# The Fourier mode mix in 64x64 tiles, with weights that GpSimd lays out on a block diagonal

## The chip, the cores and the metric

The kernel runs on one core of a Trainium2 chip. The metric is the time of one execution on the device in microseconds (us). TensorE (PE, with its weight loads shown as PEld), VectorE (DVE), ScalarE (ACT), GpSimd (POOL) and the queue that issues most transfers (SP) each follow an instruction stream of their own and meet at semaphores.

## The reference

64 images of 64x64 pixels and 3 channels pass a Fourier layer stack, then a state-space block and a mixture of experts. The change is in the four Fourier layers of the first part:

```python
x = coords @ fc0_w + fc0_b                     # 64 images, 64x64 pixels, 32 channels
for sw, cw, cb in layers:                      # four layers
    x_ft = rfft2(x, norm="ortho")
    out = einsum("bixy,ioxy->boxy", x_ft[:, :, :20, :20], sw)   # 400 modes, 32x32 weights each
    x1 = irfft2(out placed in zeros, s=(64, 64), norm="ortho")
    x = gelu(x1 + einsum("bchw,oc->bohw", x, cw) + cb)
```

The einsum over `sw` is the mode mix: for each of 400 modes a 32x32 real matrix (input channel by output channel) is applied to the mode's real and imaginary parts of all 64 images, 128 columns.

## The kernel before

A layer has three parts. The **front** (a loop of 32 rounds, two images each) turns the mixed modes back into pixels: GpSimd cuts the modes of an image pair out of `modes` into `t_in` (`cut_modes`), TensorE turns them (`pe_turn_modes`), runs the inverse transform along width (`pe_inverse_w`), the 1x1 convolution (`pe_conv`) and the inverse transform along height (`pe_inverse_h`), and ScalarE applies gelu and stores the pixels to `xt_scratch`. The **back** (a loop of 17 rounds, four images each) loads the pixels again and transforms them forward into `modes`. Then comes the **mix**, which is not a loop: its 400 matmuls stand one by one in the program. Layers are numbered 0 to 3; the modes of layer 0 come from the lift at the start of the kernel, so the program runs mix 0, front 0, back 0, mix 1, front 1, back 1, mix 2, front 2, back 2, mix 3, front 3, the head and the tail.

A float32 matmul is two records on TensorE, each with a weight load of its own: the 400 matmuls of a mix are 800 records of PE and 800 of PEld in the profile.

The modes lie on 128 partitions in four groups of 32 channels (j = 0 to 3), with five steps k of 20 modes (m) each. `pe_mix` takes the 32x32 weights of a mode straight from `w_raw`, where a column step is 400 bytes long, and writes group j to the partitions of group (j + k) mod 4. So for each (k, m) there are four matmuls in 32x32 tiles of the array. Four modes m of one k, in all four groups, make a unit (one PSUM bank; 25 units in a mix), emptied by VectorE and ScalarE in turn (`mix_out`). Units of k = 0 to 3 are run four at a time, so that all sixteen 32x32 tiles have work; the five units of k = 4 come last, one by one, and use the four tiles of the diagonal only. Which partition group a mode lands on is undone later by the table `g_h2` of the inverse transform.

`load_weights(sp, l)` loads `w_raw` in four transfers on SP. In the program of SP it stands after the first load for the convolution of the layer before, and for l = 1 to 3 it waits for the whole mix that reads the old weights (`pe_c`). GpSimd has no work in the mix.

Of the kernel before, what the change touches and what calls it, by code (L numbers as in the profile page):

```python
# [30 lines left out]
def build_kernel(nc, t, out):  # L31
    with ExitStack() as ctx:
# [6 lines left out]
        def sem(name):  # L39
# [32 lines left out]
            "pe_c", "c_dve", "c_act",  # L72
# [178 lines left out]
        MIX = [(g, k, 4 * (g % 2) + k) for g in range(5) for k in range(4)]  # L251
        MIX += [(g, 4, (4 + g) % 8) for g in range(5)]
        NMIX = len(MIX)
        MIX_DVE, MIX_ACT = (NMIX + 1) // 2, NMIX // 2

        def load_weights(sp, l):
            if l >= 1:
                sp.wait_ge(s["pe_c"], NMIX * l)
            for j in range(4):
                sp.dma_start(w_raw[32 * j:32 * j + 32, :].rearrange("p (o m) -> p o m", o=CH),  # L260
                             t[f"sw{l}"][:, :, j * MODES:(j + 1) * MODES]).then_inc(s["raw_in"], 16)

        def pe_mix(pe, l):

            pe.wait_ge(s["raw_in"], 64 * (l + 1))
            if l:
                pe.wait_ge(s["e_dve"], E0 + BACK_STEPS * l)
                pe.wait_ge(s["e_act"], E0 + BACK_STEPS * l)
            else:
                pe.wait_ge(s["bias_scaled"], 3)  # L270
            for at in list(range(0, 20, 4)) + list(range(20, NMIX)):
                units = MIX[at:at + 4] if at < 20 else MIX[at:at + 1]
                for n in range(at, at + len(units)):
                    reuse = [m for m in range(n) if MIX[m][2] == MIX[n][2]]
                    if reuse:
                        m = reuse[-1]
                        pe.wait_ge(s["c_act"] if m % 2 else s["c_dve"],
                                   (MIX_ACT if m % 2 else MIX_DVE) * l + m // 2 + 1)
                for y in range(4):
                    for g, k, bank in units:  # L280
                        for j in range(4):
                            to, m = 32 * ((j + k) % 4), 4 * g + y
                            last = mm(pe, BANK[bank][to:to + 32, 128 * y:128 * y + 128],
                                      w_raw[32 * j:32 * j + 32, 20 * k + m:CH * MODES:MODES],
                                      modes[32 * j:32 * j + 32, 2560 * k + 128 * m:2560 * k + 128 * m + 128],
                                      start=True, stop=True)
                        if y == 3:
                            last.then_inc(s["pe_c"], 1)

        def mix_out(l, p):  # L290

            eng = nc.vector if p == 0 else nc.scalar
            for n in range(p, NMIX, 2):
                g, k, bank = MIX[n]
                eng.wait_ge(s["pe_c"], NMIX * l + n + 1)
                src, dst = BANK[bank], modes[:, 2560 * k + 512 * g:2560 * k + 512 * g + 512]
                if n == 0:
                    nc.vector.tensor_scalar(dst[:, 0:64], src[:, 0:64], layer_b[:, l:l + 1], None, ALU.add)
                    src, dst = src[:, 64:], dst[:, 64:]
                if p == 0:  # L300
                    nc.vector.tensor_copy(dst, src).then_inc(s["c_dve"], 1)
                else:
                    nc.scalar.copy(dst, src).then_inc(s["c_act"], 1)
# [925 lines left out]
        def _(pool):  # L1229
# [4 lines left out]
            pool.wait_ge(s["zeroed"], 4)  # L1234
            for l in range(4):
# [3 lines left out]
                cut_modes(pool, l, PAIRS, one(0, 2))  # L1239
            tail_pool(pool)  # L1240
# [91 lines left out]
def dft_tables():  # L1332
# [7 lines left out]
    for b in range(2):  # L1340
        rows = slice(64 * b, 64 * b + 64)
        for r, m in enumerate((co, -si)):
            for kx in range(KEPT):
                tab[rows, 128 + 20 * r + 4 * (kx % KXI) + kx // KXI] = m[:, kx]
            for kk in range(KXI):
                for j in range(4):
                    tab[64 * b + 32 * r + 4 * kk + j, 376:440] = m[:, KXI * ((j - kk) % 4) + kk]
# [61 lines left out]
```

## Time and profile before

| | |
|---|---|
| median of 3 runs | 2293.93 us (2293.74 to 2295.22) |
| the profiled execution's own time | 2291.11 us |
| its span, first to last instruction | 2288.9 us |
| PE busy | 1902.5 us (83%) |
| DVE, ACT, POOL busy | 1023.1 us, 982.4 us, 211.7 us |
| granted TensorE clock, mean | 0.944 of full speed |
| instruction transfers of the largest queue | 64 packets, 1.05 MB |

Busy time is the time in which an engine has an instruction running. "Issue" in a wait column means that the engine stood still and nothing that the profile shows held it.

### The profile page before, as it was taken

How to read it: one execution, taken by the hardware profiler on the slowest of the kernel's cores; microseconds unless marked ns; L12 is line 12 of the kernel's file. 1: busy time of each engine (PE TensorE's matmuls, PEld its weight loads, DVE VectorE, ACT ScalarE, POOL GpSimd, SP SyncE). 2: the span in 40 equal slices, each digit the busy share in tenths (PEclk: the TensorE clock that was granted, in tenths of full speed). 3: DMA queues.
4: the chain of work that ended last, by engine and by line, in shares of the span. 5: the costliest groups of instructions: out<-in, count | busy, mean ns of one | idle time of the engine just before them, and what ended most of it. 6: DMA issues, size and time to landing. Idle time of an engine off the chain costs nothing.

```text
span 2288.9 us, 181560 instructions
## 1 busy us (share of the span) xinstructions
PE 1902.5 (83%) x84742; PEld 1488.4 (65%) x84742; DVE 1023.1 (45%) x1454; ACT 982.4 (43%) x1837; POOL 211.7 (9%) x177
## 2 busy tenths in 40 slices
PE   6799999997999999969998999899976663667685
PEld 5577778996777789957777999677753331222232
DVE  3343334553343345533333454344320002999858
ACT  2344443442444434424444444344457773322232
POOL 0011100000111000001110000011110000343200
PEclk8799999997999999989999999899999997799897
DMA  5344454553777745537777454377764440000000
GB/s 122 83 158 154 155 211 163 218 202 86 283 285 287 302 166 217 202 97 286 289 289 298 184 206 179 114 292 291 286 267 165 165 165 15 0 0 0 0 1 18
DMA packets 96878, 395.01 MB, mean 173 GB/s; under 512 B 34147, under 2 KB 50852, under 8 KB 50980
## 3 DMA queue, kind: packets, MB, share of 16 engines
q1 hardware_dynamic: 78372, 259.65, 33.2%
q10 hardware_dynamic: 18432, 134.23, 14.3%
q8 instruction: 64, 1.05, 0.2%
q14 instruction: 10, 0.08, 0.0%
HBM read 255.43 MB, written 138.41 MB: 172 GB/s over the span
## 4 chain that ended last, share of the span: by engine, by line
PE 67%; DVE 16%; issue 12%; ACT 3%; SPq 1%; POOL 0%; DMA 0%; DVEq 0%; ACTq 0%; POOLq 0%
PE ps_p L120 31%; PE ps_q L120 20%; PE ps_q L482 5%; PE ps_q L332 5%; DVE z_buf L925 4%; DVE z_buf L364 4%; PE ps_p L482 4%; DVE px_buf L922 2%; SPq L701 1%; ACT px_buf L649 1%; DVE px_buf L986 1%; ACT g_b L649 1%; PE ps_p L799 1%; DVE px_buf L976 1%; PE ps_p L837 0%
## 5 line engine op out<-in xcount | busy, mean ns | idle before, releaser
L364 DVE COPY z_buf<-ps_q 128x512 f32<-128x512 f32 x384 | 248.0, 688 | 554.1 <-PE ps_q L120 554.1
L120 PE MATMUL ps_q<-tabs,yt 40*32 40x64 f32 x32768 | 356.9, 228 | 40.1 <-issue 21.0
L433 ACT ACTIVATE px_buf<-ps_p 128x512 f32<-128x512 f32 x512 | 264.3, 603 | 288.1 <-PE ps_p L120 288.1
L120 PEld LDWEIGHTS ps_q<-tabs,yt 40*32 40x32 f32 x32768 | 336.9, 106 | 56.9 <-issue 55.2
L120 PEld LDWEIGHTS ps_p<-tabs,z_buf 64*64 64x64 f32 x16384 | 271.4, 136 | 145.3 <-issue 145.3
L120 PE MATMUL ps_p<-tabs,z_buf 64*64 64x64 f32 x16384 | 302.9, 222 | 21.0 <-PE ps_p L120 20.9
L321 POOL COPY t_in<-modes 128x400 f32 (+1 forms) x132 | 121.9, 923 | 1555.9 <-PE ps_q L332 816.0
L364 ACT COPY z_buf<-ps_q 128x512 f32<-128x512 f32 x128 | 75.0, 586 | 193.0 <-PE ps_q L120 193.0
L120 PE MATMUL ps_p<-tabs,px_buf 64*64 64x40 f32 (+1 forms) x8928 | 147.6, 231 | 4.3 <-issue 4.3
L120 PE MATMUL ps_p<-z_buf,conv_w 32*32 32x512 f32 (+1 forms) x4096 | 150.2, 613 | 0.0
L120 PEld LDWEIGHTS ps_p<-tabs,px_buf 64*64 64x64 f32 (+1 forms) x8928 | 141.9, 141 | 6.2 <-issue 6.2
L341 DVE COPY yt<-ps_q 40x320 f32<-40x320 f32 x264 | 127.5, 483 | 37.7 <-PE ps_q L332 35.9
L341 ACT COPY yt<-ps_q 40x320 f32<-40x320 f32 x264 | 111.3, 422 | 54.8 <-PE ps_q L332 53.3
L120 PE MATMUL ps_q<-tabs,h_w 64*64 64x40 f32 x8160 | 129.8, 227 | 0.7 <-issue 0.7
L120 PEld LDWEIGHTS ps_q<-tabs,h_w 64*64 64x64 f32 x8160 | 123.7, 135 | 9.3 <-issue 9.3
L332 PE MATMUL ps_q<-tabs,t_in 128*128 128x128 f32 x660 | 103.2, 288 | 24.3 <-POOL t_in L321 7.3
L482 PE MATMUL ps_q<-tabs,px_buf 128*128 128x128 f32 x816 | 105.3, 285 | 19.0 <-issue 11.7
L482 PEld LDWEIGHTS ps_q<-tabs,px_buf 128*128 128x128 f32 x816 | 93.0, 145 | 24.8 <-issue 24.6
L925 DVE TENSOR_TENSOR_SCAN z_buf<-px_buf 128x1024 f32<-128x1024 f32 x32 | 108.4, 3388 | 1.1
L120 PE MATMUL ps_p<-px_buf,fc 128*32 128x128 f32 (+1 forms) x1536 | 68.4, 391 | 48.6 <-ACT px_buf L649 28.2
L760 PE MATMUL ps_p<-modes,w_raw 128*128 128x512 f32 x128 | 70.9, 706 | 39.3 <-DVE px_buf L930 27.9
L492 DVE COPY px_buf<-ps_q 128x512 f32<-128x512 f32 x102 | 70.6, 692 | 71.5 <-PE ps_q L482 71.5
(196 smaller groups left out, 2174.9 us busy)
## 6 DMA issues: line engine op xcount, KB each, us to landing
px_buf<-xt_scratch SPq DMA_DIRECT2D x134, 1024.0 KB, 4.8
xt_scratch<-px_buf ACTq DMA_DIRECT2D x128, 1024.0 KB, 4.2
z_buf<-xt_scratch SPq DMA_DIRECT2D x96, 1024.0 KB, 4.8
w_raw<-in_sw SPq DMA_DIRECT2D x16, 400.0 KB, 8.1
px_buf<-in_x SPq DMA_DIRECT2D x4, 768.0 KB, 8.5
z_buf<-xr_scratch SPq DMA_DIRECT2D x128, 24.0 KB
xr_scratch<-z_buf SPq DMA_DIRECT2D x2, 768.0 KB, 7.8
xr_scratch<-g_b SPq DMA_DIRECT2D x2, 768.0 KB, 8.7
```

Source lines behind the costliest of these rows:

```text
L120: return pe.matmul(*a, skip_group_check=True, **k)
L321: nc.gpsimd.tensor_copy(dst, src).then_inc(s["t_in_ready"], 1)
L332: last = pe.transpose(ps_q[:, 128 * k:128 * k + 128], t_in[:, 128 * k:128 * k + 128], ident)
L341: last = copy(dst[:, :, 0:KEPT], src[:, 16 * e:16 * e + 16])
L364: return copy(z_px.rearrange("p (w o) -> p w o", o=CH)[:, :, c:c + 8], SLOT[half][e].rearrange("p (w o) -> p w o", o=8))
L433: nc.scalar.activation(xt_new[p][:, 512 * bank:512 * bank + 512], P_BANK[bank], ACT.Gelu).then_inc(s["x_ready"], 1)
L482: last = pe.transpose(SLOT[n % 4][e][:, 128 * g:128 * g + 128], xt_b[p][:, c:c + 128], ident)
L492: return copy(dst[:, d], src)
L649: nc.scalar.activation(g_fc[p][:, c:c + 512], (Q_BANK, P_BANK)[dh][a], ACT.Gelu, bias=fc1_b[:, 0:1]).then_inc(s["f_act"], 1)
L760: last = pe.matmul(BANK[4 * h + 2 * m + k], bc_w[:, w:w + 128], u_c[:, 1024 * h + 512 * k:1024 * h + 512 * k + 512], start=True, stop=True)
L922: V.tensor_tensor(scan_in[:, r], du[:, r], src[:, :], ALU.mult).then_inc(s["bu_done"], 1)
L925: V.tensor_tensor_scan(scan_h[:, r], decay[:, r], scan_in[:, r], 0.0, ALU.mult, ALU.add).then_inc(s["scan_done"], 1)
```

## The change

Two matmuls of neighbouring channel groups become one in a 64x64 tile. Its weights are a 64x64 block with the two 32x32 matrices on its diagonal and zeros beside them. A mix has 200 matmuls instead of 400. Since a tile moves two groups at once, a block can only be moved by an even number of places: group j of step k goes to (j + 2k) mod 4, and the table `g_h2` follows. Units are run two at a time (k = 0, 1 and k = 2, 3), which use all four 64x64 tiles; the units of k = 4 use the two of the diagonal.

The blocks are laid out by GpSimd (`spread_weights`): it clears five regions of 1280 columns (once for layer 0 in `px_buf`, once for the others in `h_t` and `g_b`) and copies each of the 20 pieces (32 partitions by 640 elements) out of `w_raw`. It does so for layer 0 at the start of the kernel, and for layer l + 1 after its last cut for layer l, thus during back l. TensorE's wait for the weights' transfer becomes a wait for the spread; the transfers wait for the spread of the layer before and no longer for its mix.

```diff
-        MIX = [(g, k, 4 * (g % 2) + k) for g in range(5) for k in range(4)]
-        MIX += [(g, 4, (4 + g) % 8) for g in range(5)]
-        NMIX = len(MIX)
+        MIX = [(g, k) for g in range(5) for k in range(4)] + [(g, 4) for g in range(5)]
+        NMIX, SPREADS = len(MIX), 4 * KXI
 
         def load_weights(sp, l):
             if l >= 1:
-                sp.wait_ge(s["pe_c"], NMIX * l)
+                sp.wait_ge(s["spread"], SPREADS * l)
...
+        def mix_weights(l, k):
+            if l == 0:
+                return w_blk[:, 6144 + 1280 * k:7424 + 1280 * k]
+            return h_t[:, 1280 * k:1280 * k + 1280] if k < 3 else g_b[:, 1280 * k - 3840:1280 * k - 2560]
+
+        def spread_weights(pool, l):
+            if l < 2:
+                for k in range(KXI):
+                    nc.gpsimd.memset(mix_weights(l, k), 0.0).then_inc(s["spread_zero"], 1)
+            pool.wait_ge(s["spread_zero"], KXI * min(l + 1, 2))
+            pool.wait_ge(s["raw_in"], 64 * (l + 1))
+            pool.wait_ge(s["t_in_ready"], TURNS * l)
+            for j in range(4):
+                rows = slice(32 * j, 32 * j + 32)
+                for k in range(KXI):
+                    dst = mix_weights(l, k)[rows, :].rearrange("p (m i o) -> p m i o", i=2, o=CH)[:, :, j % 2]
+                    src = w_raw[rows, :].rearrange("p (o k m) -> p k m o", o=CH, k=KXI)[:, k]
+                    pool.wait_ge(s["spread"], SPREADS * l + KXI * j + k)
+                    nc.gpsimd.tensor_copy(dst, src).then_inc(s["spread"], 1)
...
         def pe_mix(pe, l):
-            pe.wait_ge(s["raw_in"], 64 * (l + 1))
+            pe.wait_ge(s["spread"], SPREADS * (l + 1))
...
-            for at in list(range(0, 20, 4)) + list(range(20, NMIX)):
-                units = MIX[at:at + 4] if at < 20 else MIX[at:at + 1]
-                for n in range(at, at + len(units)):
-                    reuse = [m for m in range(n) if MIX[m][2] == MIX[n][2]]
-                    if reuse:
-                        m = reuse[-1]
+            for at in list(range(0, 20, 2)) + list(range(20, NMIX)):
+                units = range(at, at + 2) if at < 20 else range(at, at + 1)
+                for n in units:
+                    if n >= 8:
+                        m = n - 8
...
                 for y in range(4):
-                    for g, k, bank in units:
-                        for j in range(4):
-                            to, m = 32 * ((j + k) % 4), 4 * g + y
-                            last = mm(pe, BANK[bank][to:to + 32, 128 * y:128 * y + 128],
-                                      w_raw[32 * j:32 * j + 32, 20 * k + m:CH * MODES:MODES],
-                                      modes[32 * j:32 * j + 32, 2560 * k + 128 * m:2560 * k + 128 * m + 128],
+                    for n in units:
+                        g, k = MIX[n]
+                        m = 4 * g + y
+                        for x in range(2):
+                            to = 64 * ((x + k) % 2)
+                            last = mm(pe, BANK[n % 8][to:to + 64, 128 * y:128 * y + 128],
+                                      mix_weights(l, k)[64 * x:64 * x + 64, 64 * m:64 * m + 64],
+                                      modes[64 * x:64 * x + 64, 2560 * k + 128 * m:2560 * k + 128 * m + 128],
                                       start=True, stop=True)
...
             pool.wait_ge(s["zeroed"], 4)
+            spread_weights(pool, 0)
+            pool.wait_ge(s["spread"], SPREADS)
             for l in range(4):
                 cut_modes(pool, l, 0, one(0, 2))
                 with pool.Fori(1, PAIRS) as i:
                     cut_modes(pool, l, i, one(i, 2))
                 cut_modes(pool, l, PAIRS, one(0, 2))
+                if l < LAST:
+                    spread_weights(pool, l + 1)
+                    pool.wait_ge(s["spread"], SPREADS * (l + 2))
...
-                    tab[64 * b + 32 * r + 4 * kk + j, 376:440] = m[:, KXI * ((j - kk) % 4) + kk]
+                    tab[64 * b + 32 * r + 4 * kk + j, 376:440] = m[:, KXI * ((j - 2 * kk) % 4) + kk]
```

TensorE's rows at mix 0, before (a row is an instruction or a run of like ones; the names are output and inputs, `f` and `f0` being the first table):

```order
L120 MATMUL ps_q<-f 32x1
L120 MATMUL ps_p<-modes,w_raw 32x128 [waits bias_scaled,raw_in]
L120 MATMUL ps_p<-modes,w_raw 32x128 x63
L120 MATMUL ps_q<-modes,w_raw 32x128 x64
L120 MATMUL ps_p<-modes,w_raw 32x128 [waits c_dve,c_act]
```

The same place of the changed kernel:

```order
L120 MATMUL ps_q<-f0 32x1
L120 MATMUL ps_p<-modes,px_buf 64x128 [waits bias_scaled,spread]
L120 MATMUL ps_p<-modes,px_buf 64x128 x31
L120 MATMUL ps_q<-modes,px_buf 64x128 x32
L120 MATMUL ps_p<-modes,px_buf 64x128 [waits c_act,c_dve]
L120 MATMUL ps_p<-modes,px_buf 64x128 x15
```

Half as many matmuls stand in each piece, the first of them waits for the spread, and the waits for an emptied bank come every two units.

SP's rows at the start of the layers, before (first loads for the convolution of layer 0, then the weights of layer 1):

```order
L454 DMA z_buf<-xr_scratch 3x16x128 [waits pe_f0_h,x_stored]
L454 DMA z_buf<-xr_scratch 3x16x128 x3
L260 DMA w_raw<-in_sw 32x32x100 [waits pe_c]
L260 DMA w_raw<-in_sw 32x32x100 x3
L1210 UNCONDITIONAL_BRANCH
```

In the changed kernel the same place reads:

```order
L476 DMA z_buf<-xr_scratch 3x16x128 [waits pe_f0_h,x_stored]
L476 DMA z_buf<-xr_scratch 3x16x128 x3
L259 DMA w_raw<-in_sw 32x32x100 [waits spread]
L259 DMA w_raw<-in_sw 32x32x100 x3
L1232 UNCONDITIONAL_BRANCH
```

The transfers keep their place in the queue; what they wait for is another engine's, earlier work.

GpSimd's rows of the changed kernel from the end of front 0 on (the last cut of layer 0, the clearing and spreading for layer 1, the first cut of layer 1); of before, the two cuts stand next to each other:

```order
L343 COPY t_in<-modes 128x10x40 [waits pe_s3]
L272 MEMSET h_t 128x1280 x3
L272 MEMSET g_b 128x1280 x2
L282 COPY h_t<-w_raw 32x20x32 [waits t_in_ready,spread,raw_in,spread_zero]
L282 COPY h_t<-w_raw 32x20x32 [waits spread] x2
L282 COPY g_b<-w_raw 32x20x32 [waits spread] x2
...
L343 COPY t_in<-modes 128x10x40 [waits c_act,pe_s3,c_dve,spread]
```

The 20 copies of a spread wait for one another and stand between the cuts of two layers.

## Rows read from the trace of the kernel before

**Rows 1.** The page: span; an instruction queue's packets, MB, share; the last chain by engine.

```profile
span 2288.9 us, 181560 instructions
...
q8 instruction: 64, 1.05, 0.2%
...
PE 67%; DVE 16%; issue 12%; ACT 3%; SPq 1%; POOL 0%; DMA 0%; DVEq 0%; ACTq 0%; POOLq 0%
```

**Rows 2.** Timeline, PE, mix 2: start, length, records, idle before.

```profile
976.52 1.91 PE L120 MATMUL ps_p<-modes,w_raw 32*32 32x128 f32 x119 [0.66 <-DVE h_w L535]
...
980.14 1.60 PE L120 MATMUL ps_q<-modes,w_raw 32*32 32x128 f32 x99 [1.13 <-issue]
...
983.55 1.61 PE L120 MATMUL ps_p<-modes,w_raw 32*32 32x128 f32 x100 [1.33 <-issue]
...
994.12 2.95 PE L120 MATMUL ps_q<-modes,w_raw 32*32 32x128 f32 x99 [1.32 <-issue]
...
996.93 1.13 PE L120 MATMUL ps_p<-modes,w_raw 32*32 32x128 f32 x31
```

**Rows 3.** Windows: length, busy PE, PEld, DVE, ACT, POOL, clock, DMA share, GB/s.

```profile
64.00:89.00 25.00, 18.79 (x800) 16.76 (x800) 8.64 (x14) 6.56 (x12) 0.07 (x1) 0.73 0.04 8
...
985.00:987.00 2.00, 0.66 (x46) 0.43 (x32) 1.28 (x2) 1.07 (x2) 0.00 (x0) 1.00 0.00 0
987.00:989.00 2.00, 2.00 (x127) 1.78 (x127) 0.58 (x1) 0.48 (x2) 0.00 (x0) 1.00 0.03 8
```

**Rows 4.** Timeline, PE: the starts of mixes 0, 1 and 3.

```profile
64.06 2.42 PE L120 MATMUL ps_p<-modes,w_raw 32*32 32x128 f32 x116 [0.63 <-DVE layer_b L1289]
...
519.04 1.91 PE L120 MATMUL ps_p<-modes,w_raw 32*32 32x128 f32 x119 [0.65 <-DVE h_w L535]
...
1428.08 2.01 PE L120 MATMUL ps_p<-modes,w_raw 32*32 32x128 f32 x127 [0.66 <-DVE h_w L535]
```

**Rows 5.** Timeline, PE: first rounds of fronts 0 to 3, until their second rounds begin.

```profile
108.93 2.73 PE L120 MATMUL ps_q<-tabs,yt 40*32 40x64 f32 x256
...
116.20 2.72 PE L120 MATMUL ps_q<-tabs,yt 40*32 40x64 f32 x256
...
552.73 1.82 PE L120 MATMUL ps_q<-tabs,yt 40*32 40x64 f32 x110 [4.97 <-issue]
...
562.71 2.73 PE L120 MATMUL ps_q<-tabs,yt 40*32 40x64 f32 x256
...
1001.70 1.42 PE L120 MATMUL ps_q<-tabs,yt 40*32 40x64 f32 x115 [1.16 <-DVE yt L341]
1008.97 2.05 PE L120 MATMUL ps_q<-tabs,yt 40*32 40x64 f32 x128 [5.85 <-issue]
...
1018.97 1.27 PE L120 MATMUL ps_q<-tabs,yt 40*32 40x64 f32 x106
...
1460.35 0.92 PE L120 MATMUL ps_q<-tabs,yt 40*32 40x64 f32 x43 [1.06 <-issue]
...
1466.84 2.72 PE L120 MATMUL ps_q<-tabs,yt 40*32 40x64 f32 x256
```

**Rows 6.** Timeline, SP's transfers: first convolution loads of layers 0 and 1, a weight load.

```profile
64.89 1.30 SPq L454 DMA_DIRECT2D z_buf<-xr_scratch  x4
...
502.42 0.43 SPq L451 DMA_DIRECT2D z_buf<-xt_scratch  x1
...
998.10 4.15 SPq L260 DMA_DIRECT2D w_raw<-in_sw  x4
```

**Rows 7.** Timeline, PE: a phase of the inverse height transform, in 64x64 tiles.

```profile
113.56 1.18 PE L120 MATMUL ps_p<-tabs,z_buf 64*64 64x64 f32 x64
```

**Rows 8.** Groups of POOL: count, busy us and mean ns, idle before.

```profile
L321 POOL COPY t_in<-modes 128x400 f32 x124 | 114.7, 925 | 791.0 <-PE ps_q L332 791.0
...
L1233 POOL MEMSET t_in<- 128x1280 f32 x1 | 1.2, 1168 | 0.0
```

**Rows 9.** Window while the first weights land (columns as in rows 3).

```profile
24.00:26.00 2.00, 0.71 (x62) 0.70 (x64) 0.00 (x0) 0.00 (x0) 0.00 (x0) 1.00 0.06 7
```

More of the change, by code:

```diff
@@ L71, in build_kernel @@
             "pe_lift", "lift_dve", "lift_act", "pe_comp", "comp_ok", "pads_zero",
-            "pe_c", "c_dve", "c_act",
+            "pe_c", "c_dve", "c_act", "spread_zero", "spread",
             "t_in_ready", "pe_s3", "s3_dve", "s3_act", "pe_e", "e_dve", "e_act", "pe_px", "pe_ph", "x_ready",
@@ L293, in mix_out @@
             for n in range(p, NMIX, 2):
-                g, k, bank = MIX[n]
+                g, k = MIX[n]
                 eng.wait_ge(s["pe_c"], NMIX * l + n + 1)
-                src, dst = BANK[bank], modes[:, 2560 * k + 512 * g:2560 * k + 512 * g + 512]
+                src, dst = BANK[n % 8], modes[:, 2560 * k + 512 * g:2560 * k + 512 * g + 512]
                 if n == 0:
```

## The prediction

> **What bounds the kernel now.** I read the chain that ended last first: TensorE holds 67% of it, and 12% is "issue", time in which an engine waits for nothing that the profile shows [rows 1]. So TensorE is the bound, and the question is where its issue time lies in the part that changes.
>
> The timeline of a mix answers that. Mix 2 is the quietest. From its second piece on it runs some 128 records, stands still for 1.1 to 1.3 us with "issue", and runs on: the pieces start at 980.14 and 983.55, 3.41 us apart [rows 2]. A stop comes every 128 records, also in the middle of a unit and before any bank is used again, so it is not the wait for an emptied bank. 128 records with their 128 weight loads are 256 instructions. The page has 64 packets of 1.05 MB on an instruction queue [rows 1], 16 KB each, which is 256 instructions of 64 bytes. The windows show such a packet land: a 2 us window in the mix has either no traffic or 8 GB/s, which is 16 KB [rows 3]. The reading: straight-line code arrives in pieces of 256 instructions, the next is asked for when the last is entered, and takes about 3.4 us. A mix of 800 records needs over six of them, and TensorE runs a piece faster than the next comes.
>
> Two more things follow. At the end of a mix the five units of k = 4 use only the four tiles on the diagonal: 99 records take 2.95 us, or 29.8 ns each at full clock [rows 2]. This is the row nearest to four 64x64 tiles with 128 columns. And the first round of each front also waits for code: 5.85 us in front 2 and 4.97 us in front 1, but 1.06 us in front 3 [rows 5]. Before fronts 1 and 2 the next layer's weights are being loaded (998.10, 4.15 us of issuing [rows 6]); before front 3 nothing is. I take the long stops to be code packets behind those loads. A later round takes 116.20 - 108.93 = 7.27 us [rows 5].
>
> From mix start [rows 2, 4] to the start of the front's second round [rows 5], before: 44.87 us (layer 0), 43.67, 42.45, 38.76; together 169.75 us. This stretch holds all that I expect to move.
>
> **The change, part by part.**
>
> *Half the records.* A mix falls from 800 to 400 records, 3.1 code pieces. 20 units (320 records) rotate over four tiles, so 320 x 29.8 ns = 9.5 us; the five of k = 4 (80 records) have two tiles, so 80 x 59.6 ns = 4.8 us. Together 14.3 us, and since 29.8 ns holds one drain of the pipeline, I take 14.0. A code piece then runs 128 x 29.8 ns = 3.8 us, longer than the 3.4 us in which the next comes: the stops in the mix go, barely. Before, mix 2 took 996.93 + 1.13 - 976.52 = 21.5 us. Bounds for a record: the inverse height transform has 64x64 tiles with half the columns, 64 records in 1.18 us, 18.4 ns each [rows 7]. Twice that is 36.9 ns, the upper end (drain and weight loads counted double); the lower end is 27 ns, the row of 29.8 less its drain.
>
> The tiling page of the Trainium skill speaks against the change (TensorEngine Tiling (Array Packing), Key Properties and the tables): the array is 16 independent tiles of 32x32 but only 4 of 64x64, and half of each new block is zeros. By that rule a record of the four-tile kind costs four times one of the sixteen-tile kind.
>
> The same worked from rows: sixteen tiles in rotation would need a quarter of 29.8 ns, so 640 x 7.5 + 160 x 29.8 ns = 9.6 us for a mix that takes 21.5. The array is not what the mix uses up, and there is room for 14.0.
>
> *Emptying the banks.* Still 25 copies by two engines; VectorE's share of mix 0 is 8.64 us [rows 3], under 14, and a bank is wanted again only eight units later. Nothing added.
>
> *After the mix.* First cut, turn and copy to `yt`: 1001.70 - 998.06 = 3.6 us, unchanged. In the front's first round I expect one stop of about 2 us (its inverse transform along width has 10.6 ns a record, 256 in 2.72 us [rows 5], so a piece of 1.4 us meets a packet of 3.4 us), and I add 1.4 us because after such a stop front 2 ran 128 records in 2.05 us [rows 5], 16.0 ns each, as at half clock. So layers 1 to 3 take 14.0 + 3.6 + 7.3 + 2.0 + 1.4 = 28.3 us each.
>
> *The weight loads move.* In layers 1 and 2 the loads now follow the first convolution load directly (502.42 in layer 1 [rows 6], 16.6 us before the mix) and are over before straight-line code begins; behind them on SP stands the second convolution load, which waits for the first convolution anyway. The long stops of fronts 1 and 2 go with them; that is in the 28.3. In layer 0 they start at 64.89 + 1.30 = 66.2 us, in the mix itself, so one or two code packets of mix 0 take some 7 us (5.85 plus the 1.42 us run before it [rows 5]) instead of 3.4, about 5 us of stop. Mix 0 also starts at half clock (mean 0.73 over it before [rows 3]), 2 us. Layer 0: 28.3 + 5 + 2 = 35 us.
>
> *GpSimd's spread.* Copy of a piece: 640 elements by the row of the cut, 925 ns for 400 elements with a strided source [rows 8], so 1.48 us, and some 0.1 us to wait for the one before: 20 x 1.6 = 32 us. The five clears (1.17 us each [rows 8]) end before the weights land, about 24 us, when the window's DMA share has fallen to 0.06 [rows 9]. Spread 0 ends near 56 us; TensorE wants it at 64.06 [rows 4]. Cover 8 us: it is gone at 2.0 us a copy, and every 0.1 us beyond delays mix 0 by 2 us. Spreads 1 to 3 (32 us, the first with 6 us of clears) lie in a back of over 150 us, where GpSimd has nothing else; the next cut queued behind them waits for the mix anyway. That they slow the copies of VectorE I price at 0 to 1 us a layer, for cuts run beside those copies in every front now.
>
> *Sum.* After: 3 x 28.3 + 35 = 119.9 us, against 169.75: 50 us less. 2291.1 - 50 = 2241 for the profiled execution; the median of the runs lies 2.8 us above it, so **2244 us**.
>
> Bounds: best, 27 ns a record (13.0 us a mix), a stop of 1.5 us, full clock, layer 0 in 30: 3 x 25.4 + 30 = 106, 64 us less, 2230. Worst, 36.9 ns in four tiles (16.6 us a mix), the first round 3 us longer for its clock and 3 us more of stops: 3 x 34 + 42 = 144, 26 us less, 2268.
>
> **The rivals.**
>
> *Only two 64x64 tiles run at once.* 53 to 60 ns for all 400 records, 21 to 24 us a mix: no gain there, and only the stops in the fronts shrink, some 15 us. 2279. For it: no row has this shape with 128 columns. Against: the phase in 64x64 tiles has 18.4 ns for 64 columns, where two tiles at a time would need half of 53 ns or more, 27.
>
> *The stops in the mix are not code.* Then something per unit paces it, the units are as many as before, and the loads' new place gives nothing: 2294. Against it: the 128 records between stops whatever the unit, and the packets in the windows. The Trainium skill's rule for this case (Runtime: NRT & Kernel Launch, Instruction fetch mechanics) is that code streams in 16 KiB blocks and that the cost of crossing one is mostly hidden. The trace agrees on the block and not on the hiding.
>
> *One tile at a time (the slower side).* If the two passes of a matmul held up all others, a record would cost four times 27 to 30 ns, 43 us or more a mix: 20 us longer than now, 4 x 20 - 15 = 65 us slower, 2359. It decides from about 75 ns a record. Against it stands [rows 7] again.
>
> *Spread 0 is late.* At 2.5 us a copy mix 0 starts 10 us late: 2254, inside my range. Slower than before only from some 4.5 us a copy, three times the row.
>
> *The array's rate decides after all (slower too).* Then each mix grows by the ratio 14.0 to 9.6 us, 4.4 us more, four times 18 us: 2312. For it only the count of tiles; against it that mix 2 takes more than twice its 9.6 us.
>
> **How the numbers follow.** Forecast as worked out 0.84, with its own range of 2230 to 2268 (a late spread is in it); two tiles 0.07; not code 0.04; one tile 0.02; the array's rate 0.01; a very late spread or something unseen 0.02. Runs of this kernel lie within 0.07%, and 0.2% (4.6 us) is about what can be told from no change. Faster: 0.84 + 0.07 + part of the rest, 0.92; same 0.04; slower 0.04. The range for 8 in 10 is that of the forecast, 2230 to 2268.
>
> **What the profile will show.** Instruction packets near 52 instead of 64 (4 x 800 instructions less). Mixes of 13 to 16 us with records of 27 to 37 ns and hardly an "issue" stop in mixes 1 to 3, but one or two of some 3 us in mix 0; no stop above 3.5 us in fronts 1 and 2. Copies of 1.3 to 1.7 us on GpSimd, the twentieth before 60 us. The forecast is wrong if the records come at 50 ns or more, if stops stay every 128 records with a longer period, or if TensorE waits for GpSimd at mix 0.

## The result, and the profile after

The changed kernel takes 2239.51 us in the median of 4 runs (2234.03 to 2242.13) against 2294.57 us for the kernel before (2293.74 to 2296.32, 4 runs): a ratio of 0.976, interval 0.9741 to 0.9779. It is faster, 4.5 us under the 2244 us predicted. The profiled execution took 2238.12 us, with a mean granted clock of 0.954 (before 0.944).

The page after (span; busy time, share and instructions of each engine; the instruction queue; the chain that ended last):

```profile
span 2236.3 us, 178461 instructions
...
PE 1879.4 (84%) x83142; PEld 1473.1 (66%) x83142; DVE 1025.1 (46%) x1454; ACT 984.0 (44%) x1837; POOL 329.0 (15%) x267
...
q8 instruction: 52, 0.85, 0.2%
...
PE 67%; DVE 16%; issue 11%; ACT 3%; SPq 1%; POOL 0%; DMA 0%; DVEq 0%; ACTq 0%; POOLq 0%
```

There are 1,600 records of PE fewer and 12 packets of code fewer [rows 1]; GpSimd works 117 us more, and the chain holds none of it. The span falls by 52.6 us, PE's busy time by 23.1 only: most of the gain is time in which TensorE stood still.

The timeline of TensorE in mix 2 and the first round of front 2, after, to be read beside [rows 2] and [rows 5]:

```profile
945.01 1.20 PE L120 MATMUL ps_p<-modes,h_t 64*64 64x128 f32 x34 [0.65 <-DVE h_w L557]
...
946.77 1.18 PE L120 MATMUL ps_q<-modes,h_t 64*64 64x128 f32 x34
...
952.01 1.18 PE L120 MATMUL ps_p<-modes,h_t 64*64 64x128 f32 x34
...
953.76 3.69 PE L120 MATMUL ps_q<-modes,g_b 64*64 64x128 f32 x64
957.25 1.07 PE L120 MATMUL ps_p<-modes,g_b 64*64 64x128 f32 x16
...
960.08 0.77 PE L354 MATMUL ps_q<-tabs,t_in 128*128 128x128 f32 x5 [1.76 <-POOL t_in L343]
962.01 1.83 PE L120 MATMUL ps_q<-tabs,yt 40*32 40x64 f32 x163 [1.16 <-DVE yt L363]
966.01 1.59 PE L120 MATMUL ps_q<-tabs,yt 40*32 40x64 f32 x93 [2.17 <-issue]
...
974.53 2.72 PE L120 MATMUL ps_q<-tabs,yt 40*32 40x64 f32 x256 [0.25 <-issue]
```

A group of four units, 64 records, starts 1.75 us after the one before ((952.01 - 945.01) / 4), 27.3 ns a record, and no row of the mix has a wait behind it until the front cuts its modes. The k = 4 units take 3.49 us for 64 records (957.25 - 953.76), 54.5 ns each. The mix ends at 958.32, 13.31 us after its start; before it was 21.54 [rows 2]. One stop is left, 2.17 us in the front's first round.

The kept traces also hold the time of every 16 KB packet of the instruction queue, and these show what ends the stops. In mix 2 before, packets had landed at 978.85, 982.17, 985.50, 989.13 and 992.65 us, and TensorE went on at 980.14, 983.55, 986.97, 990.38 and 994.12, each time 1.25 to 1.47 us later. The same holds for all 115 "issue" stops of over 0.4 us that the mixes and the fronts' first rounds have in the thirteen traces of this study: whether the stop was 0.43 or 6.24 us long, TensorE went on 1.19 to 1.72 us after a packet had landed.

Layer 0, after, to be read beside the first rows of [rows 4] and [rows 5]:

```profile
63.63 1.98 PE L120 MATMUL ps_p<-modes,px_buf 64*64 64x128 f32 x64 [0.63 <-DVE layer_b L1316]
...
70.25 1.21 PE L120 MATMUL ps_q<-modes,px_buf 64*64 64x128 f32 x36 [0.43 <-issue]
...
78.00 4.53 PE L120 MATMUL ps_q<-modes,px_buf 64*64 64x128 f32 x40 [3.38 <-issue]
82.32 1.56 PE L120 MATMUL ps_p<-modes,px_buf 64*64 64x128 f32 x16
...
91.95 1.18 PE L120 MATMUL ps_q<-tabs,yt 40*32 40x64 f32 x64 [1.12 <-issue]
...
100.34 2.77 PE L120 MATMUL ps_q<-tabs,yt 40*32 40x64 f32 x256
```

Mix 0 takes 20.25 us: the same 400 records, 3.81 us of stops, and some 3.1 us for a lower clock. The windows of mixes 0 and 2 (columns as in [rows 3]) show the clock, 0.84 in one and 1.00 in the other:

```profile
63.00:84.00 21.00, 16.44 (x401) 15.85 (x400) 8.89 (x17) 7.02 (x12) 0.00 (x0) 0.84 0.59 85
...
945.00:960.00 15.00, 13.32 (x400) 13.08 (x400) 9.12 (x14) 7.04 (x12) 0.83 (x1) 1.00 0.02 4
```

Mix 0 split at its stop shows where the clock fell:

```profile
63.00:74.60 11.60, 10.54 (x345) 10.20 (x344) 7.83 (x15) 5.85 (x10) 0.00 (x0) 1.00 0.97 139
...
76.50:78.00 1.50, 0.01 (x1) 0.01 (x1) 0.00 (x0) 0.00 (x0) 0.00 (x0) 0.52 0.00 0
78.00:83.40 5.40, 5.40 (x52) 5.40 (x54) 0.69 (x1) 1.17 (x2) 0.00 (x0) 0.50 0.01 3
```

It stood at its upper level (2.4 GHz) until the stop, fell to the lower one (1.2 GHz) while TensorE stood still, and stayed there for the rest of the mix. The DMA share beside the mixes, 0.59 against 0.02, says what else differs: the weights of layer 1 arrive during mix 0. Their packets of 400 bytes move from 66.10 to 76.40 us, and the code packet for which TensorE stands still from 74.61 to 78.00 moves at their end, from 75.44 to 76.75. Before, the load and the packet of front 0's stop of 5.59 us lie in the same way (89.50 to 100.04, and 97.66 to 99.10).

SP's and GpSimd's timelines, after, to be read beside [rows 6] and [rows 8] (two weight loads; the clears and the 20 copies of spread 0):

```profile
64.71 5.53 SPq L259 DMA_DIRECT2D w_raw<-in_sw  x4
...
492.01 11.65 SPq L259 DMA_DIRECT2D w_raw<-in_sw  x4
```

```profile
4.42 5.57 POOL L272 MEMSET px_buf<- 128x1280 f32 x5
...
23.97 27.60 POOL L282 COPY px_buf<-w_raw 32x640 f32<-32x640 f32 x20 [13.98 <-issue]
```

The weights of layer 2 are on their way 16 us before mix 1, which starts at 508.15. Spread 0 ends at 51.57, 12 us before mix 0 wants it.

Put together by landmarks of the timeline, from the start of a mix to the start of the front's second round:

| layer | before: mix + first round | after: mix + first round | saved |
|---|---|---|---|
| 0 | 23.98 + 20.89 = 44.87 | 20.25 + 16.46 = 36.71 | 8.2 |
| 1 | 22.81 + 20.86 = 43.67 | 13.32 + 14.94 = 28.26 | 15.4 |
| 2 | 21.54 + 20.91 = 42.45 | 13.31 + 16.21 = 29.52 | 12.9 |
| 3 | 24.60 + 14.16 = 38.76 | 13.31 + 15.08 = 28.39 | 10.4 |
| sum | 169.75 | 122.88 | 46.9 |

32.7 us of this lie in the mixes and 14.1 in the first rounds. The other 5.7 us of the 52.6: the backs of layers 0 to 2 are 2.4, 1.3 and 1.5 us shorter (in back 0 all of it in the first two rounds, 27.82 for 30.17 us, among stops with "issue" as in a front), the later rounds of the fronts 1.1 in sum, mix 0 starts 0.4 earlier, and the stretch after front 3 is 0.9 longer. That the backs gained by the change is not shown: the three together take 549.4 us here and 554.6 before, but 554.1 in experiment 1 and 556.3 in experiment 11, whose backs are the same code as here. The 1.1 hides two larger numbers. From its second round on, front 1 falls from 230.79 to 226.90 us, and front 3 grows from 226.92 to 229.92, though nothing in these rounds was changed. Experiments 6 to 11 are about that.

### The profile page after: what moved, and what is told of

It reads as the page before. It is cut to its first block, busy times and chain, and to the rows that moved or that the text cites. A ratio compares the mean times of both kernels' runs of the same rounds, so it can differ in the third digit from the quotient of the medians.

```text
span 2236.3 us, 178461 instructions
## 1 busy us (share of the span) xinstructions
PE 1879.4 (84%) x83142; PEld 1473.1 (66%) x83142; DVE 1025.1 (46%) x1454; ACT 984.0 (44%) x1837; POOL 329.0 (15%) x267
## 4 chain that ended last, share of the span: by engine, by line
PE 67%; DVE 16%; issue 11%; ACT 3%; SPq 1%; POOL 0%; DMA 0%; DVEq 0%; ACTq 0%; POOLq 0%
PE ps_p L120 31%; PE ps_q L120 20%; PE ps_q L354 5%; PE ps_q L504 5%; DVE z_buf L947 5%; DVE z_buf L386 4%; PE ps_p L504 4%; DVE px_buf L944 2%; SPq L723 1%; ACT px_buf L671 1%; DVE px_buf L1008 1%; ACT g_b L671 1%; PE ps_p L821 1%; DVE px_buf L998 1%; PE ps_q L149 0%
## 5 line engine op out<-in xcount | busy, mean ns | idle before, releaser
L504 PEld LDWEIGHTS ps_q<-tabs,px_buf 128*128 128x128 f32 x816 | 91.2, 144 | 23.4 <-issue 23.1
L679 DVE TENSOR_SCALAR h_t<-ps_p,h_bias 128x128 f32 (+1 forms) x32 | 11.2, 351 | 202.9 <-PE ps_p L120 202.9
```

The lines of the kernel that those rows point to most:

```text
L504: last = pe.transpose(SLOT[n % 4][e][:, 128 * g:128 * g + 128], xt_b[p][:, c:c + 128], ident)
```

## The experiments

All comparisons are by the ratio to the kernel before on the same chip (before's medians there were 2296 to 2299 us), and by landmarks of the traces. Each run has one trace, and single runs of the kernel before lie between 2285.07 and 2307.13 us on one chip, so that a few us in one trace may be chance.

**1. The weight loads wait for the mix again.** Is it their new place that shortens the first rounds?

```diff
-                sp.wait_ge(s["spread"], SPREADS * l)
+                sp.wait_ge(s["pe_c"], NMIX * l)
```

> The changed kernel, but the weight loads wait for the whole mix again, as before the change. Theory (code packets queue behind the loads): the stops of 1 to 2 us in the first rounds of fronts 0 to 2 grow to 5 to 6 us, some 4 us more each and 1 to 2 us of half clock, while mix 0 loses its stop of 3.38 us and most of its half-clock tail (5 us): 6 to 10 us slower than the changed kernel, 2246 to 2250. Rival (the loads' place does not matter, the stops are branch or loop costs): within 2 us of 2239.5, with stops below 2.5 us in all fronts.

Measured: 2249.84 us, ratio 0.9783 (0.9763 to 0.9804). TensorE's rows: the end of mix 0, and the stops in the first rounds of fronts 0 and 1:

```profile
76.30 1.07 PE L120 MATMUL ps_p<-modes,px_buf 64*64 64x128 f32 x16
...
90.56 1.19 PE L120 MATMUL ps_q<-tabs,yt 40*32 40x64 f32 x64 [6.24 <-issue]
...
536.95 1.39 PE L120 MATMUL ps_q<-tabs,yt 40*32 40x64 f32 x78 [5.91 <-issue]
```

All four mixes take 13.3 us, mix 0 as well, with no stop. The stops of fronts 0 to 2 are back at 6.24, 5.91 and 5.61 us, and front 3, before which nothing is loaded, has 1.47. So the long stops are code packets behind the weight loads, as read from [rows 5]. The landmarks sum to 129.06 us for 122.88. Of these 6.2 us, 5.8 lie in layers 0 to 2 and are what the loads' new place is worth in these two traces; 0.4 lie in layer 3, before which nothing is loaded. The new place brings 12.7 us in the first rounds of fronts 0 to 2 and costs 6.9 in mix 0, where the loads now fall. The halved records make up the rest of the 46.9. The two ratios alone do not separate the kernels: their intervals overlap (0.9763 to 0.9779).

**2. The same tiles, twice the records.** Each matmul of the changed kernel is split into two of 64 columns. The tiles, the weights and the columns per mix stay; the instructions double. If code paces a mix, the stops return; if the shape of the tiles made the gain, most of it stays.

```diff
-                            last = mm(pe, BANK[n % 8][to:to + 64, 128 * y:128 * y + 128],
...
+                            for c in (0, 64):
+                                o = 2560 * k + 128 * m + c
+                                last = mm(pe, BANK[n % 8][to:to + 64, 128 * y + c:128 * y + c + 64],
+                                          mix_weights(l, k)[64 * x:64 * x + 64, 64 * m:64 * m + 64],
+                                          modes[64 * x:64 * x + 64, o:o + 64], start=True, stop=True)
```

> The changed kernel with each 64x64 matmul of the mix split into two of 64 columns: the same tiles, weights, columns and banks, but 800 records a mix again. Theory (code): stops of 1 to 1.4 us return every 128 records, a mix takes 20 to 23 us instead of 13.3, and the fronts' first rounds change little: 30 to 42 us slower than the changed kernel, 2270 to 2282. Rival (the new shape, its contiguous weights or the smaller units made the mix short): records of 64 columns cost 16 to 18.4 ns, a mix 13 to 15 us, at most 7 us slower in all, up to 2247.

Measured: 2289.0 us, ratio 0.996 (0.9942 to 0.9978), 64 packets again. TensorE in mix 2:

```profile
978.14 0.80 PE L120 MATMUL ps_p<-modes,h_t 64*64 64x64 f32 x37 [1.70 <-issue]
...
982.00 0.84 PE L120 MATMUL ps_q<-modes,h_t 64*64 64x64 f32 x36 [1.67 <-issue]
...
985.65 0.84 PE L120 MATMUL ps_p<-modes,h_t 64*64 64x64 f32 x37 [1.46 <-issue]
```

The stops return, 3.9 and 3.7 us apart (before 3.41 [rows 2]), and the mixes take 26.80, 22.46, 23.11 and 23.44 us. Over 970 to 994 us TensorE is busy 15.96 of 24.00 us at full clock. The landmarks give back 161.4 - 122.9 = 38.5 of the 46.9 us. Mix 2 is 9.8 us longer than in the changed kernel: 7.25 us are its five stops (0.86 us at 974.24 and 1.56 at 989.68 beside those above), and some 2.5 are records, since two of 64 columns cost more than one of 128. So it is the count of instructions that made the mix faster, three quarters of it by way of the stops.

The kernel came out slower than the 2270 to 2282 us expected. The later rounds of fronts 0 and 1 (231.21 and 231.10 us, for 227.15 and 226.90) give back 8.3 us more, and those of front 3 take 3.0 less. In front 0 it is one round of 11.00 us, which still ran at the lower clock; the changes in fronts 1 and 3 are the subject of experiments 6 and 7.

**3. The kernel before with contiguous weights.** Its weights come with a column step of 400 bytes, the new blocks have neighbouring columns. This edit takes neighbouring columns in the old mix (each mode is then mixed with other weights than its own).

```diff
-                                      w_raw[32 * j:32 * j + 32, 20 * k + m:CH * MODES:MODES],
+                                      w_raw[32 * j:32 * j + 32, 32 * (20 * k + m):32 * (20 * k + m) + 32],
```

> The kernel before, with the 32x32 weights read from 32 neighbouring columns instead of columns 400 bytes apart (so the modes are mixed with other weights than the reference's; the work is the same). Theory (code): the records between stops get shorter, perhaps 11 ns instead of 16, the stops longer, and the mixes keep their 21 to 25 us: within 6 us of before. Rival (weight loads with a long step paced the old mix): 640 records at 5 ns less and more, 3 to 4 us a mix or up to 10, 12 to 40 us faster than before.

Measured: 2297.84 us, ratio 0.9998 (0.9982 to 1.0015), no difference. TensorE in mix 2:

```profile
975.55 1.51 PE L120 MATMUL ps_q<-modes,w_raw 32*32 32x128 f32 x99 [1.55 <-issue]
...
978.98 1.51 PE L120 MATMUL ps_p<-modes,w_raw 32*32 32x128 f32 x100 [1.46 <-issue]
```

The same 99 records run in 1.51 us instead of 1.60 [rows 2], the stop grows from 1.1 to 1.55, and the pieces start 3.43 us apart (3.41 before). A record thus fell from 16.2 to 15.3 ns only, where 11 were expected, so the test is a small one; but what TensorE gains inside a piece it spends waiting for the next. The old mix runs at the rate of its code, and the column step is no part of the gain that shows (the interval is about 4 us to either side).

**4. Every copy of the spread twice.** What would the spread cost with its cover gone?

```diff
-        NMIX, SPREADS = len(MIX), 4 * KXI
+        NMIX, SPREADS = len(MIX), 8 * KXI
...
-                    pool.wait_ge(s["spread"], SPREADS * l + KXI * j + k)
-                    nc.gpsimd.tensor_copy(dst, src).then_inc(s["spread"], 1)
+                    for r in range(2):
+                        pool.wait_ge(s["spread"], SPREADS * l + 2 * (KXI * j + k) + r)
+                        nc.gpsimd.tensor_copy(dst, src).then_inc(s["spread"], 1)
```

> The changed kernel with every copy of the spread done twice. Reading of the trace: spread 0 took 27.6 us and ended at 51.6, TensorE wanted it at 63.6, so 12 us were covered. Twice as long it ends at 79, mix 0 starts 15 to 16 us later, and the spreads in the backs (55 us in over 150) stay hidden: 14 to 18 us slower than the changed kernel, 2253 to 2258, all of it before mix 0. Rival (spreads slow the back by sharing memory ports): each back gets longer too, by 1 us or more, and the loss is above 18 us.

Measured: 2261.5 us, ratio 0.9836 (0.981 to 0.9862). GpSimd's spread 0, and a row of TensorE in mix 0:

```profile
25.09 55.01 POOL L283 COPY px_buf<-w_raw 32x640 f32<-32x640 f32 x40 [15.10 <-issue]
```

```profile
80.15 3.69 PE L120 MATMUL ps_p<-modes,px_buf 64*64 64x128 f32 x64 [15.39 <-POOL px_buf L283]
```

The wait has a name now, GpSimd's copy of `px_buf`. Mix 0 starts 16.5 us later than in the changed kernel (80.15 - 63.63), since the spread ends 28.5 us later (80.10 and 51.57) and 12 us of that were cover. The spreads in backs 1 and 2, doubled too, are hidden: from the start of mix 1 to that of mix 3 it is 874.2 us, in the changed kernel 873.8. From mix 0 to mix 1 there are 2.7 us more, 2.6 of them in back 0 (185.49 for 182.88 us). Back 0 took 186.98 in experiment 1, where no copy is doubled, so these are not shown to come from the spread. The ratio's difference is 0.0076, 17.5 us; the profiled execution stood 2.2 us above its median, and the rest of its 25.6 us lies in front 3 (2.0) and behind it (4.0, at a lower clock in parts of it), where GpSimd spreads nothing.

**5. All weight loads inside the fronts.** One of the four transfers after each of the convolution loads 3 to 6, away from straight-line code altogether.

```diff
-                load_conv(sp, l, 0)
-                if l < LAST:
-                    load_weights(sp, l + 1)
-                with sp.Fori(1, PAIRS) as i:
+                for i in range(7):
+                    load_conv(sp, l, i)
+                    if l < LAST and i >= 3:
+                        load_weights(sp, l + 1, [i - 3])
+                with sp.Fori(7, PAIRS) as i:
```

> The changed kernel, with the four weight transfers of the next layer issued one by one behind the convolution loads of rounds 3 to 6 of the front, while the loop's code is already on the chip. Theory (code packets behind the weight loads make the stops): mix 0 falls from 20.25 to 13.3 us, front 0's first round keeps a stop of 1 to 2.2 us, from mix 0 to front 0's second round 36.7 becomes 28 to 29.5 us, and nothing else moves: 6 to 9 us faster than the changed kernel, ratio to before 0.972 to 0.9735. Rival (the loads cost as much wherever they go, now by delaying convolution loads): rounds 3 to 7 of the fronts get longer by 1 us or more each and the gain is below 3 us.

Measured: 2248.36 us, ratio 0.9802 (0.977 to 0.9834): 0.4% above the changed kernel's ratio, with intervals that just overlap. TensorE in front 2, rounds 4 and 5:

```profile
999.31 1.15 PE L120 MATMUL ps_p<-z_buf,conv_w 32*32 32x512 f32 x32 [1.69 <-DMA z_buf<-xt_scratch]
...
1009.17 1.15 PE L120 MATMUL ps_p<-z_buf,conv_w 32*32 32x512 f32 x32 [2.53 <-DMA z_buf<-xt_scratch]
```

Layer 0 shows what was hoped, mix 0 takes 13.32 us and the stretch 29.68 instead of 36.71 (experiments 6 and 7 come to the same without moving the loads). But in fronts 1 and 2 the loads hold up the convolution's pixels: three rounds of front 2 take 9.0, 11.1 and 10.5 us and four of front 1 some 8.0 to 8.2, instead of 7.25, and the later rounds are 9.4 us longer in front 2 and 3.6 in front 1. A transfer moved off the code's way stood in another's. In front 0, whose convolution loads are small (3 channels), it costs 0.9 us. The 6 to 9 us of gain that were expected did not come.

**6. and 7. Thirty-two, or 162, counting instructions at the start of TensorE's program.** These are for the rounds that were longer without a change in them. In those rounds of front 3 the 256 records of the inverse along width take 2.82 us, as this row of the changed kernel shows, against 2.72 in other fronts (974.53 above):

```profile
1505.93 2.82 PE L120 MATMUL ps_q<-tabs,yt 40*32 40x64 f32 x256
```

What differs between fronts is where their loop lies in the program. From its start to the next multiple of 256 instructions it is 127, 63, 254 and 189 instructions in the kernel before for fronts 0 to 3, of which front 1 is long; 159, 127, 94 and 61 in the changed one, of which front 3 is long. Adding instructions ahead shifts all four.

```diff
+            for _ in range(32):
+                settle(pe)
```

> The changed kernel with 32 instructions that do nothing but count, put at the start of TensorE's program. A side question: why the rounds of one front take 7.37 to 7.39 us and of the others 7.25 (front 1 of the kernel before, front 3 of the changed one). Theory (where a 256-instruction code piece ends inside the loop): counted in the program, the slow fronts start 61 to 63 instructions ahead of a multiple of 256, the fast ones 94, 127, 159, 189 or 254. With 32 more, front 2 starts 62 ahead and front 3 29 ahead: front 2 gets the long rounds and front 3 the short ones. Rival (the layer or its data): front 3 stays the slow one. The time stays within 3 us of the changed kernel either way.

> The same with 162 instructions: the fronts start 253, 221, 188 and 155 ahead of a multiple of 256. Theory (code piece's end): no front has the long rounds, front 3 gains 30 x 0.11 us, 3 us faster than the changed kernel if the 162 instructions are hidden in the wait for the first transfer (7.3 us). Rival (layer): front 3 keeps its 7.37 us rounds, the time stays or grows by the instructions' own time, up to 4 us.

Measured: 2245.09 us, ratio 0.9782 (0.9747 to 0.9818) with 32, and 2252.66 us, 0.9813 (0.9786 to 0.9841), with 162. With 32 the distances are 127, 95, 62 and 29. Front 2 becomes long (230.94 us, the row below), as expected, but front 3 stays long (229.76), which was not. With 162 (253, 221, 188, 155) no front is long, all four within 227.0 to 227.4 us.

```profile
1068.68 2.83 PE L120 MATMUL ps_q<-tabs,yt 40*32 40x64 f32 x256
```

What I had not foreseen is the price of the padding. With 162, the first row of TensorE in the program reads

```profile
25.68 3.62 PE L149 MATMUL ps_q<-tabs,px_buf 128*96 128x128 f32 x16 [25.68 <-issue]
```

where the changed kernel starts at 7.12 us, when its first image has landed. The "issue" time is that of the counting instructions themselves, which the page does not count as busy. These rows show them with 162 and with 32 (times of one in ns, then the first and the last start in us):

```profile
L132 PEldq EVENT_SEMAPHORE  x162: 51/51/51, 0.8 to 25.4; - x162
```

```profile
L132 PEldq EVENT_SEMAPHORE  x32: 51/51/51, 0.8 to 5.6; - x32
```

They start 0.15 us apart. The 32 are over before the first image has landed (first matmul at 6.96 us) and cost nothing; the 162 are not, which the expectation had them be. TensorE made part of it good and reached mix 0 at 74.89, 11.3 us late.

Both runs show one thing more. Their weight loads stand where the changed kernel has them, and yet mix 0 takes 13.32 and 13.54 us without a stop, not 20.25. With 162 the load was over at 77.21, soon after the late start of the mix. With 32 it runs through the mix, at a larger DMA share (columns as in [rows 3]):

```profile
62.30:75.60 13.30, 13.30 (x400) 13.05 (x400) 8.41 (x13) 7.03 (x12) 0.00 (x0) 1.00 0.84 145
```

Here the weights' packets move from 68.91 to 78.98 us. Two code packets had landed at 65.97 and 69.86, and the next, which moved from 75.33 to 76.74, was not needed before the mix ended at 75.60. So in these traces a load beside the mix costs something where a code packet that is soon needed falls into it. Whether one does is not the 32 instructions' doing alone: the load also began 6.6 us after the start of the mix here, and 2.5 us after it in the changed kernel.

**8. Experiments 5 and 7 together.**

> Both edits, the loads in the front and 162 instructions ahead. By the theories 9 to 12 us faster than the changed kernel, ratio to before 0.971 to 0.9725. If the two are not independent, the gain of the loads alone.

Measured: 2259.85 us, ratio 0.9838 (0.981 to 0.9867). Both costs are there at once: mix 0 starts at 77.75 us, and the later rounds of fronts 1 and 2 take 237.04 and 231.35 us. The parts had to be cut smaller.

**9. to 11. Only what paid.** The weights of layer 1 alone are loaded in front 0, after its convolution loads 3 to 6. And 16 small matmuls, whose results nobody uses, stand ahead of the loop of front 3 (64 instructions, which moves its distance from 61 to 253). Number 9 has both edits, 10 the loads alone, 11 the matmuls alone.

```diff
+            for _ in range(16 if l == LAST else 0):
+                mm(pe, BANK[6][0:32, 0:32], ident[0:32, 0:32], ident[0:32, 0:32], start=True, stop=True)
...
-                load_conv(sp, l, 0)
-                if l < LAST:
+                early = 1 if l else 7
+                for i in range(early):
+                    load_conv(sp, l, i)
+                    if l == 0 and i >= 3:
+                        load_weights(sp, 1, [i - 3])
+                if 0 < l < LAST:
...
-                with sp.Fori(1, PAIRS) as i:
+                with sp.Fori(early, PAIRS) as i:
```

> The changed kernel with two edits drawn from the runs so far: only the weights of layer 1 are loaded in the front (rounds 3 to 6 of front 0, whose convolution loads are small), and 16 small matmuls (64 instructions, into a free bank, results unused) stand ahead of the loop of front 3, so that it starts 253 instead of 61 instructions ahead of a multiple of 256. Theory: mix 0 takes 13.3 us instead of 20.25 and front 0 loses 1 us or less, 6 us in all; front 3 has rounds of 7.25 us, 3 us; together 8 to 10 us faster than the changed kernel, span 2226 to 2229. Rival: the loads cost front 0 as much as they cost front 2 in the run with all loads moved (9 us), then no gain from them and 3 us in all.

> The first of these edits alone: 5 to 7 us faster than the changed kernel, span 2229 to 2232, front 3 still with rounds of 7.37 us.

> The second alone: front 3 has rounds of 7.25 us instead of 7.37, 3 us less from its second round to the head; span 2232 to 2235 where mix 0 has the stops that it had. If front 3 stays at 7.37, the place of a code piece's end is not what makes its rounds long.

| | median us | ratio | interval | layer 0's stretch | front 3, later rounds |
|---|---|---|---|---|---|
| changed kernel | 2239.51 | 0.976 | 0.9741 to 0.9779 | 36.71 | 229.92 |
| 9: both | 2232.08 | 0.9722 | 0.9701 to 0.9743 | 32.29 | 226.79 |
| 10: loads | 2236.09 | 0.9745 | 0.9719 to 0.9772 | 30.24 | 230.10 |
| 11: matmuls | 2239.36 | 0.9746 | 0.972 to 0.9772 | 34.03 | 227.02 |

The inverse along width in front 3, with the loads alone, and then with the matmuls alone:

```profile
1497.32 2.82 PE L120 MATMUL ps_q<-tabs,yt 40*32 40x64 f32 x256
```

```profile
1497.06 2.73 PE L120 MATMUL ps_q<-tabs,yt 40*32 40x64 f32 x256
```

The shift does its part in the traces: the later rounds of front 3 are 2.9 us shorter, at the price of 16 matmuls in front 3's first stretch (28.90 us in number 11 and 31.01 in number 9, for 28.39). For the loads this is not shown. Layer 0's stretch is 6.5 us shorter in number 10 than in the changed kernel, but it is 34.03 us in number 11 and 29.91 and 30.14 in numbers 6 and 7, all with the loads unmoved. With the loads in the front mix 0 has no stop in numbers 5, 8, 9 and 10; with the loads unmoved it has one of 2.0 to 3.4 us in the changed kernel and in numbers 4 and 11, and none in 6 and 7.

In the times each half lies within the interval of the changed kernel, so that neither is shown faster by itself; both together are the fastest kernel of the study, 0.9722, and the intervals just overlap (0.9743 and 0.9741). Number 11 was expected at a span of 2232 to 2235 us and had 2239.6: its backs took 6.9 us more than those of the changed kernel, with the same code. In number 9 mix 0 ran its first 64 records in twice the time of the others (3.28 us against 1.75), at a granted clock of 0.53 from 63.6 to 67.2 us.

## Why the prediction was right, point by point

- **The stops in the mix are code.** Right. 52 packets were forecast and counted; the stops vanish in mixes 1 to 3, return when the records are doubled (experiment 2), eat a gain inside a piece (experiment 3), and end 1.19 to 1.72 us after a code packet has landed in all 115 cases. The forecast's sentence that they go "barely" was right too: a piece of 128 records now runs 3.5 us (128 x 27.3 ns), and the packets of [rows 2] came every 3.41. The rival that the stops are not code falls. The Trainium skill (Runtime: NRT & Kernel Launch, Instruction fetch mechanics) has code arriving in blocks of 16 KiB and calls the cost of crossing one mostly hidden. It is hidden in the new mix and was not in the old one, where some 1.1 to 1.3 us stood open at each block [rows 2].
- **The length of a mix.** Forecast 14.0 us, measured 13.3. The record of four tiles took 27.3 ns (29.8 taken, lower bound 27), that of two tiles 54.5 (59.6). The rivals with two tiles, one tile or the array's own rate for every record fall with this. The row of 2.95 us for 99 records [rows 2] is 99 x 27.3 ns and 0.25 us that come once at its end; I had taken such a remainder off once for the whole mix, and not out of the price of a record.
- **After the mix.** The gap was 3.69 us in mix 2 (3.6). The one stop of about 2.0 us was 1.99, 2.17 and 1.65 in fronts 1 to 3. The term for the half clock behind it was too small: front 2's first round took 974.53 - 962.01 = 12.52 us, and without its stop and a round of 7.25 there are 3.1 us left, where 1.4 stood in the sum; fronts 1 and 3 have 2.0 to 2.5. The 1.4 is what the lower clock costs the 256 records of the inverse along width (some 5.4 ns each); it was granted from 964.0 to 970.8 us (0.50), over the turn and most of the convolution as well. The errors in the mix and in the clock cancel almost, by luck: 28.3, 29.5 and 28.4 us for layers 1 to 3, forecast 28.3 each.
- **Layer 0.** Forecast 35, measured 36.7, but of other parts. Of the 5 us for code behind the loads 3.81 came, and they are not sure to come: in the runs with the loads unmoved the stops of mix 0 go from none (numbers 6 and 7) to 3.81. The 2 us of clock had the wrong cause: mix 0 was to start at half clock as it did before, and it started at full clock and lost 3.1 us behind the stop. In the front the stop was 1.12 us, where 2.0 stood in the sum, and the half clock behind it took 4.0 us, where 1.4 stood (100.34 - 87.92 us less the stop and a round of 7.25). Experiment 1 shows mix 0 without stop and half clock when the loads leave it.
- **The spread.** 27.6 us for 32, a cover of 12 us for 8, the copies 1.32 us in the mean (1.48 by the row of the cut). Experiment 4 overruns the cover, and the wait appears where the rival of a late spread put it.
- **The sum.** 46.9 us where 50 were forecast, mostly for layer 0 and the clock of front 2. That the time still came out 4.5 us lower is none of the forecast's merit: 5.7 us came from stretches that it held unchanged. Most of that is in the backs, which differ by more than that between runs of the same code; front 1 gave 3.9 us and front 3 took 3.0.
- **The worst bound.** Its layers 1 to 3 were put at 34 us, which holds one of the two additions of 3 us that its sentence names (clock and stops). With both a layer has 28.3 + 2.6 + 6 = 36.9 us, and the bound would lie some 9 us above 2268. The result does not depend on it.

Left open: why a round is 0.10 to 0.11 us longer when a multiple of 256 instructions falls 29 to 63 instructions behind the start of its loop (29, 61, 62 and 63 were seen), and not at 94 or more. And what lets the clock fall at the start of mix 0 in some kernels (before, and number 9): in the changed kernel and in numbers 2, 4 and 11 it fell in a stop of 2.0 us or more, or within 1.3 us of its end, and numbers 1, 5, 6, 7, 8 and 10, with no stop in mix 0, kept the upper level through it (granted clock 1.00).

## What to carry to other kernels

In straight-line code on TensorE, read the distance between "issue" stops in instructions: where it is constant, whatever the work, and each stop ends at the same short time after a packet of code has landed, the kernel pays for its code, and fewer and larger instructions are worth more than faster ones. Then look at what else is being transferred while such code runs, since a packet that comes behind a load cost three times the usual stop here (5.9 for 2.0 us). Whether one fell there differed between runs of nearly the same code, so one trace does not price it; and move the load only to where no other transfer is urgent. A change in code length also moves every loop behind it, so a difference of a few microseconds in a loop that was not touched need not come from the change's own work.

## What the runs showed that was not expected

- The same loop of 256 small records takes 2.72 or 2.82 us by its place in the program: over the 31 later rounds of a front some 3 to 4 us (226.9 against 229.9 to 230.9). 64 instructions ahead of the loop removed it (experiment 11).
- A counting instruction takes 0.15 us of TensorE's queue: 162 of them at the start of the program put its first matmul from 7.12 to 25.68 us, and 32 were hidden.
- The same weight load beside the changed kernel's mix 0 cost 6.9 us in one trace and nothing in another (experiment 6), by where the code packets fell.
- Four 64x64 tiles with 128 columns take 27.3 ns a float32 record, and with 64 columns 18.4 ns, as [rows 7] had shown, so a record of half the columns costs two thirds of a whole one.
